# A step list written out by hand in place of a list scheduler, with row flags, gate exp and gelu table moved between engines

## The chip, the cores and the metric

The kernel runs on the 8 cores of one Trainium2 chip. Each core computes one of 8 sequences by itself, from inputs of its own (x and ctx) and weights that all cores share; the cores exchange nothing. The metric is the device time of the slowest core in microseconds. On each core, TensorE (PE) multiplies matrices, VectorE (DVE), ScalarE (ACT) and GpSimd (POOL) work on tiles, and SyncE (SP) issues transfers. Each engine runs its own instructions in order and waits on semaphores for the others.

## The reference

One sequence is 256 tokens of width 128, with a context of the same shape. Four decoder layers follow each other:

- Layer 0: self attention under a given mask, cross attention to ctx under a second mask, feed-forward of width 512, each with a residual and a layer norm. 16 heads of 8 columns. Masked scores are minus infinity, so a row with all keys masked comes out as NaN.
- Layer 1: causal self attention, then cross attention with key and row masks that come from the zeros of its input, with lengths read off the first row of scores; then a feed-forward of width 128.
- Layer 2: an encoder layer on ctx and a decoder layer with linear attention (features elu + 1, 8 heads of 16 columns). The decoder's second attention takes its keys and values from the encoder's result.
- Layer 3: self attention, cross attention to the normed ctx, then 8 experts of width 512 with gelu. A router gives each token its two best experts; their weights are a softmax over the two logits, which is 1/(1+e) and e/(1+e) with e = exp(second - first).

## The kernel before

The work is a list of 470 named steps. `program_steps` makes the entries: a kind, a name, a stream (0 for the decoder, 1 for the side work on ctx), and the steps it needs. `plan` then places them one at a time: of all steps that are ready by `needs` and by the pairs in `follows`, it takes the one with the least of start time less urgency less a bias by kind (`AHEAD`), with durations from the table `LASTS`. The result is one order of steps, and every engine issues its share of each step in that order. So a step's place in the list is its place in the queue of each engine that it uses, SP's and POOL's too.

Names: `a0` to `a5` are the six softmax attentions. In each, `q`, `ql`, `k`, `w` are queries, their low parts, keys, values; `qs0`, `qs1`, `ks0`, `ks1` stack the heads of groups 0 and 1; `m2/3` is the row maximum of head 3 of group 2 (PE scores, DVE reduction); `s2` splits a group's maxima in two bfloat16 parts on POOL (`neg_split`), `n2` turns them (`negatives`: PE, ACT, and for groups 2 and 3 a transfer by SP); `e2/3` recomputes the scores and takes the exp (PE, ACT); `v2`, `r2` multiply by the values and scale the rows (`values`, `out_rows`). In a2 and a3, `l` and `z` are the lengths. `o0t`, `o0` are the output projection; `n0s`, `n0` the statistics and the normalising of a norm; `h1`, `h2`, `x1`, `y1`, `x2`, `d0`, `d1`, `q3`, `q4`, `h3` turn its result for the next product (`turn`); `f0` to `f10` are its affine parts or blends; `p0` to `p10` add a bias on POOL. `le`, `ls` and `lc` are the encoder's, the decoder's self and the decoder's cross linear attention, each with `k`, `q`, `kv`, `o`, `t`; `ff0`, `ff1`, `ffe`, `ffd` are feed-forwards (`u` is the first half). `r`, `g`, `gt`, `mix0` to `mix8` are router, gates, turned gates and experts. `mb`, `masks`, `mn` are mask bits, turned masks and the NaN flags of fully masked rows; `c`, `cc`, `k3`, `e0` to `e2` turn or double tiles of ctx; `room1` to `room3` fill key tiles.

Two PSUM banks (`W`) are handed out in the order of the list: a step that needs one waits until the step two banks earlier has been read. Three banks hold maxima and three hold exps. Ahead of the steps of stream 0 named in `KEEP_WARM`, PE runs filler matmuls (10 before each `turn`, which are left out for the loads).

The row flags `mn` run on POOL from the raw masks: one comparison and eight halving products, then two scalings. The gate's exp runs on ACT, just ahead of the first gelu, which needs another function table. SP issues the five later weight loads and the broadcast rows behind `a0k`:

```python
                for st in steps:
                    if st.kind in kinds:
                        kinds[st.kind](st)
                    if st.name == "a0k":
                        load_rest(st)
```

Of the kernel before, what the change touches and what calls it, by code (L numbers as in the profile page):

```python
# [99 lines left out]


LASTS = {
    "load": [("DMA", 0.9), ("WAIT", 1.5)], "turn": [("PE", 0.25), ("ACT", 0.4)], "stats": [("DVE", 0.75), ("POOL", 0.7)],
    "normalise": [("DVE", 0.5)], "affine": [("POOL", 1.5)], "centre": [("DVE", 0.45)], "blend": [("DVE", 0.45)],
    "prebias": [("POOL", 0.75)],
    "mask_bias": [("DVE", 0.45)], "rowmask": [("DVE", 0.5)], "key_rows": [("PE", 0.25), ("DVE", 0.5)],
    "mask_keys": [("DVE", 0.6)], "mask_rest": [("DVE", 2.4)],
    "queries": [("PE", 0.6), ("ACT", 0.45)], "low": [("DVE", 1.3)], "nonzero": [("DVE", 0.5)],
    "keys": [("PE", 0.6), ("ACT", 0.45), ("DVE", 1.3)],
    "stack": [("PE", 0.65), ("DVE", 0.65)],  # L110
    "vals": [("PE", 0.6), ("ACT", 0.4)],
    "lengths": [("PE", 0.5), ("DVE", 1.8)], "no_keys": [("PE", 0.2), ("DVE", 0.4)],
    "maxima": [("PE", 0.22), ("DVE", 0.62)], "neg_split": [("POOL", 0.6)],
    "negatives": [("PE", 0.1), ("ACT", 0.3)],
    "exps": [("PE", 0.22), ("ACT", 0.48)], "values": [("PE", 1.05), ("DVE", 0.4)],
    "out_rows": [("PE", 0.22), ("DVE", 0.4)],
    "out_turn": [("PE", 0.25), ("ACT", 0.4)], "out_product": [("PE", 0.5), ("DVE", 0.35)], "addz": [("DVE", 0.3)],
    "up": [("PE", 1.0), ("ACT", 0.5)], "down": [("PE", 1.0), ("DVE", 0.35)],
    "lin_q": [("PE", 0.6), ("DVE", 0.35), ("ACT", 0.3), ("DVE", 0.35)],
    "lin_k": [("PE", 1.0), ("DVE", 0.35), ("ACT", 0.6), ("DVE", 0.35)], "lin_kv": [("PE", 0.6), ("DVE", 0.4)],  # L120
    "lin_out": [("PE", 0.8), ("DVE", 0.8)], "logits": [("PE", 0.3), ("DVE", 1.0), ("ACT", 0.3)],
    "gates": [("DVE", 1.2)], "gates_turn": [("PE", 0.3), ("ACT", 0.5)], "expert_bias": [("PE", 0.5), ("DVE", 0.4)],
    "expert": [("PE", 3.55), ("WAIT", -2.5), ("ACT", 2.4), ("DVE", 0.5)], "store": [],
    "double": [("DVE", 0.4)], "prepare": [("ACT", 1.0)], "mask_bits": [("DVE", 0.7)], "masks": [("PE", 0.9), ("DVE", 0.8)],
    "mask_nan": [],
}
TABLE_OF = {"exps": "Exp", "lin_q": "Exp", "lin_k": "Exp", "logits": "Exp", "expert": "Gelu"}
TABLE_LOAD = 1.3
HOP = 0.119

URGENCY = 0.0149

AHEAD = {
    "logits": -0.02, "neg_split": 0.58, "normalise": 0.87, "negatives": 0.13, "stats": 0.88, "prepare": -0.02,
    "double": 0.92, "expert": -1.37, "load": -1, "affine": 0.46, "addz": 0.25, "turn": 0.14, "lengths": 0.47,
    "up": 0.35}
LAG = 55.4


def hops_of(kind, p):  # L140

    hops = LASTS[kind]
    if kind in ("out_product", "down") and not (p.get("acc") or p.get("b2")):
        return hops[:1]
    if kind == "exps":
        pe = hops[0][1] + 0.21 * (p["mask"] in (0, 1)) + 0.21 * (p["g"] < PICKED_GROUPS)
        return [("PE", pe), *hops[1:]]
    if kind == "maxima" and p["mask"] in (0, 1):
        return [*hops[:1], ("DVE", 0.7)]
    if kind == "stack" and p["on"] == "act":  # L150
        return [hops[0], ("ACT", 1.3)]
    if kind == "stack" and p["on"] == "both":
        return [hops[0], ("ACT", 0.65)]
    if kind == "negatives" and p["g"] >= PICKED_GROUPS:
        return [*hops, ("DMA", 0.65), ("WAIT", 1.8)]
    return hops
# [140 lines left out]
def program_steps():  # L297
# [21 lines left out]
    def attention(n, w, bias, mask, lengths, needs, rows=(), with_keys=()):  # L319
# [60 lines left out]
        in_order(n)  # L380

    def in_order(n):

        order, issued = [], 0
        for i in range(-LEAD, HEADS + 4):
            g, k = divmod(i, GROUP)
            while issued < min(HEADS, i + 1 + (LEAD if i > 1 else FIRST_LEAD + max(i, 0))):
                order.append(f"m{issued // GROUP}/{issued % GROUP}")
                issued += 1
            if i >= 0 and k == 0 and g < GROUPS and g < PICKED_GROUPS:  # L390
                order += [f"s{g}", f"n{g}"]
            soon = (i + EARLY) // GROUP
            if (i + EARLY) % GROUP == 0 and 0 <= soon < GROUPS and soon >= PICKED_GROUPS:
                order += [f"s{soon}", f"n{soon}"]
            if 0 <= i < HEADS:
                order.append(f"e{g}/{k}")
            if i >= GROUP and k == VALUES_AT:
                order.append(f"v{g - 1}")
            if i >= GROUP and k == ROWS_AT:
                order.append(f"r{g - 1}")  # L400
        for before, name in zip(order, order[1:]):
            follows[n + name] = n + before
# [172 lines left out]

def plan():
# [3 lines left out]


    entries, follows = program_steps()
    own_time = {name: lasts(kind, p) for kind, name, _, p, _ in entries}
    followers = {name: [m for _, m, _, _, needs in entries if name in needs] for name in own_time}
    left = dict(own_time)
    changed = True
    while changed:
        longer = {name: t + max((left[m] for m in followers[name]), default=0) for name, t in own_time.items()}
        changed, left = longer != left, longer
    done, free, unplaced = {}, {}, list(entries)  # L590
    banks = {"wide": [0] * WIDE_BANKS, "maxima": [0] * MAX_BANKS, "exps": [0] * EXP_BANKS}
    count, steps, by, released, table = {}, [], {}, [], "Exp"
# [2 lines left out]
    def earliest(kind, p, needs):

        t = max((done[n] for n in needs), default=0)
        for what, banks_of in banks.items():
            if what == ("exps" if kind == "expert" else kind) or (what == "wide" and uses(kind, p)[1]):
                ahead = WIDE_BANKS if what == "wide" else MAX_BANKS if what == "maxima" else EXP_BANKS  # L600
                t = max(t, banks_of[-ahead])
        hops = hops_of(kind, p)
        return max(t, free.get(hops[0][0], 0)) if hops else t
# [3 lines left out]
    def bank_free(kind, p):

        wide = uses(kind, p)[1]
        return not wide or all(len(released) + len(wide) <= w + WIDE_BANKS for w in open_banks.values())  # L610

    while unplaced:
        ready = [e for e in unplaced if all(n in done for n in e[4]) and follows.get(e[1], e[1]) in {*done, e[1]}
                 and bank_free(e[0], e[3])]
        starts = {e[1]: earliest(e[0], e[3], e[4]) for e in ready}
        kind, name, s, p, needs = min(ready, key=lambda c: (
            starts[c[1]] - URGENCY * (left[c[1]] - LAG * c[2]) - AHEAD.get(c[0], 0)))
        unplaced = [e for e in unplaced if e[1] != name]
        t, read = starts[name], 0
        for engine, duration in hops_of(kind, p):  # L620
            if engine != "WAIT":
                t = max(t, free.get(engine, 0))
# [1510 lines left out]
```

## Time and profile before

| what | us |
|---|---|
| median of 3 runs | 323.88 (323.01 to 324.9) |
| profiled execution, its own time | 321.71 |
| span of its slowest core (1 of 0 to 7) | 319.9 |
| spans of all cores | 316.5 to 319.9 |
| PE busy | 257.6 (81%) |
| DVE busy | 171.1 (53%) |
| ACT busy | 123.6 (39%) |
| POOL busy | 54.2 (17%) |

The profile is one execution, seen on the slowest core. Its time is 1.8 us above the span, for what lies around the first and last instruction. Busy PE time counts filler matmuls and pipelined matmuls that overlap, so 81% is not the share of useful work.

### The profile page before, as it was taken

The numbers are of one execution on the slowest core, as the hardware profiler recorded it, in microseconds if no ns is written. First come the engines' busy times: TensorE is split into PE (matmuls) and PEld (weight loads), VectorE is DVE, ScalarE is ACT, GpSimd is POOL, SyncE is SP. The second block draws the span as 40 slices with busy tenths as digits, with TensorE's granted clock in tenths as the row PEclk, the third lists the DMA queues.
The fourth block names the chain that finished last, engine by engine and source line by source line (L and its number), as shares of the span: only waits on it lengthen the run. The fifth ranks groups of instructions, "written<-read, shape, count | busy, mean of one in ns | idle before, by whom it ended". The sixth has DMA issues, their size and how long they took to land. (4 is left out here: it accounts for less than half of the span.)

```text
span 319.9 us, 5172 instructions; the slowest of 8 cores (316.5 to 319.9 us)
## 1 busy us (share of the span) xinstructions
PE 257.6 (81%) x1777; PEld 157.5 (49%) x1777; DVE 171.1 (53%) x585; ACT 123.6 (39%) x252; POOL 54.2 (17%) x133
## 2 busy tenths in 40 slices
...
GB/s 144 44 204 342 81 2 47 136 3 1 22 4 42 142 3 0 29 132 0 3 12 12 2 0 1 0 2 42 141 1 0 27 0 3 1 0 2 0 0 18
DMA packets 10209, 13.15 MB, mean 41 GB/s; under 512 B 1104, under 2 KB 7368, under 8 KB 10056
## 3 DMA queue, kind: packets, MB, share of 16 engines
...
q8 instruction: 15, 0.25, 0.3%
q14 instruction: 10, 0.08, 0.1%
q10 hardware_dynamic: 144, 0.04, 0.1%
HBM read 10.27 MB, written 0.13 MB: 33 GB/s over the span
## 5 line engine op out<-in xcount | busy, mean ns | idle before, releaser
L1427 ACT ACTIVATE P<-ST 128x512 f32<-128x512 f32 (+1 forms) x96 | 52.3, 579 | 33.1 <-PE ST L1147 20.4
L959 PE MATMUL SA<-max_pick,identb 128*128 128x512 bf16 x154 | 39.3, 384 | 0.0
L1880 DVE TENSOR_REDUCE NEG<-SA 128x2 f32<-128x512 f32 x48 | 30.4, 683 | 5.6 <-PE SA L1101 5.6
L1101 PE MATMUL SA<-PK,PQ 128*128 128x256 bf16 (+1 forms) x96 | 19.0, 295 | 11.2 <-DVE NEG L1876 5.2
L1554 POOL TENSOR_TENSOR RS<-MV,minus_half 128x2 f32<-128x2 f32 x15 | 10.6, 705 | 101.0 <-DVE MV L1702 101.0
L1184 PE MATMUL W<-P,V 128*32 128x256 f32 (+1 forms) x384 | 24.9, 376 | 3.0 <-ACT P L1427 2.9
L1876 DVE CUSTOM_DVE_ANT_0 HB<-SA,mask_q 128x256 f32<-128x256 f32 x64 | 23.1, 420 | 4.7 <-PE SA L1101 4.3
L1885 DVE COPY OG<-W 128x256 f32<-128x256 f32 x24 | 10.2, 425 | 25.7 <-PE W L1184 25.7
L1584 POOL TENSOR_SCALAR HL<-NEG 128x8 bf16<-128x8 f32 x24 | 5.7, 236 | 101.8 <-DVE NEG L1880 58.3
L1306 PE MATMUL ST<-XT,EXPERT 128*128 128x256 f32 x64 | 19.5, 392 | 2.8 <-ACT HB L1484 2.0
L959 PEld LDWEIGHTS SA<-max_pick,identb 128*128 128x128 bf16 x154 | 15.3, 99 | 11.7
L1405 ACT ACTIVATE PQ<-W,ones_row 64x512 bf16<-64x512 f32 x20 | 13.6, 682 | 18.7 <-PE W L1045 18.5
L1484 ACT ACTIVATE HB<-ST,COL 128x256 f32<-128x256 f32 x32 | 15.0, 475 | 14.9 <-PE ST L1306 14.8
L1101 PE MATMUL SA<-SK,SQ 126*128 126x256 bf16 (+1 forms) x96 | 20.1, 314 | 0.0
L1129 PE MATMUL ST<-PQ,PK 128*128 128x256 bf16 x96 | 20.0, 288 | 0.0
L1312 PEld LDWEIGHTS W<-EXPERT,HB 128*128 128x128 f32 x128 | 18.8, 191 | 1.8 <-issue 0.3
L1312 PE MATMUL W<-EXPERT,HB 128*128 128x128 f32 x128 | 19.0, 275 | 0.2 <-issue 0.2
L2019 DVE SCALAR_TENSOR_TENSOR X<-W,G,X 128x128 f32<-128x128 f32 x16 | 4.9, 346 | 26.3 <-PE W L1312 26.3
L1433 ACT ACTIVATE MT<-W 128x256 bf16<-128x256 bf16 x24 | 8.8, 383 | 24.8 <-PE W L1158 16.5
L1147 PE MATMUL ST<-MT,max_pick 128*128 128x512 bf16 x40 | 17.0, 426 | 1.0 <-ACT MT L1433 0.8
L1101 PEld LDWEIGHTS SA<-PK,PQ 128*128 128x128 bf16 x96 | 7.8, 102 | 20.3 <-DVE NEG L1876 6.3
L1045 PE MATMUL W<-Q,select_q 128*128 128x256 bf16 x72 | 14.4, 347 | 3.3 <-issue 1.4
...
## 6 DMA issues: line engine op xcount, KB each, us to landing
...
```

The costliest lines, as they stand in the source:

```text
L959: pe.matmul(SA[0][:, :], identb[:, :], max_pick[:, :, :].rearrange("p j c -> p (j c)"), start=True, stop=True)
L1045: last = pe.matmul(bank[:, i * T:(i + 1) * T], select[:, part, 2 * st.g + i, :], parts[:, part, :], start=(part == 0 and i == 0), stop=(pa ...
L1101: last = pe.matmul(bank[:, at:at + n_keys], query[:, qt * 128:(qt + 1) * 128], key[:, 0:n_keys], start=True, stop=st.mask != "causal", ski ...
L1129: last = pe.matmul(bank[:, at:at + n_q], key[:, kt * 128:(kt + 1) * 128], query[:, first:SEQ], start=(kt == 0 and st.mask not in (0, 1)), ...
L1147: last = pe.matmul(bank[:, :].rearrange("p (k q) -> p k q", k=QT), max_pick[:, j, :], MT[:, g, :].unsqueeze(1).to_broadcast([128, QT, SEQ] ...
L1184: last = pe.matmul(bank[32 * j:32 * j + 32, first:SEQ], v[:, kt, at:at + PV_ROWS], P[:, *probs(g, j, kt * SEQ, SEQ - first)], start=(kt == ...
L1306: pe.matmul(ST[n % EXP_BANKS][:, 0:T], EXPERT[:, 0, e, c * 128:(c + 1) * 128], XT[0][:, :], start=True, stop=True).then_inc(prob_full, 1)
L1312: last = pe.matmul(bank[:, t * 128:(t + 1) * 128], HB[0][:, (e - 1) % 2, d, t * 128:(t + 1) * 128], EXPERT[:, 1, e - 1, d * 128:(d + 1) * ...
L1427: act.activation(P[:, *probs(st.g, st.k, 0, used)], ST[n % EXP_BANKS][:, 0:used], ACT.Exp, scale=ATTN_SCALE).then_inc(sem["prob"], 1)
L1484: act.activation(HB[0][:, st.e % 2, c, :], ST[n % EXP_BANKS][:, 0:T], ACT.Gelu, bias=col("M_fb1", st.e * CHUNKS + c)).then_inc(sem["prob"], 1)
L1876: ins = dve.tensor_tensor_reduce(out=masked_scores[:, 2 * (n % 2) + qt, :], in0=tile[:, qt, :], in1=mask_q[:, st.mask, qt, :], scale=1.0, ...
L1880: ins = dve.tensor_reduce(dst, tile, AX.X, ALU.max)
```

## The change

The scheduler, its durations and its `follows` pairs are gone. The order of the 470 steps is written out in `ORDER`; `plan` walks it and keeps the accounts of semaphores and banks as before. The list differs from the former order in many places: some steps of the side stream and of keys, values and stacks stand elsewhere, and inside the attentions `n1`, `n2`, `s`, `v` and exps are interleaved otherwise. The set of steps is the same.

Beside that: `mn` now needs `masks` and runs as eight one-column matmuls on PE, which sum the turned masks, and two DVE instructions; the POOL chain is gone. The gate's exp becomes a pow with base e on POOL. A one-column gelu on ACT stands behind the last exp of a5.

```diff
@@ program_steps
-    add("mask_nan", "mn", ["x"], 1)
     add("masks", "masks", ["mb"], 1)
+    add("mask_nan", "mn", ["masks"], 1)
...
+                if (n, e) == ("a0", 0):
+                    needs.append("mn")
                 add("out_rows", f"{n}r{e}", needs, attn=n, g=e, mask=mask, lengths=lengths)
@@ the order (parts of it)
+load0 x mb load1 a0w a0q a0ql a0k a0qs0 a0ks0 a0ks1 a0qs1 a0m0/0 a0m0/1 a0m0/2 room1 room2 a0m0/3 a0m1/0 a0m1/1
+masks a0m1/2 a0m1/3 a0m2/0 a0s0 a0n0 a0e0/0 a0e0/1 a0m2/1 a0m2/2 a0e0/2 a0s1 a0m2/3 a0e0/3 a0m3/0 a0m3/1 a0n1 a0e1/0
+a0s2 a0m3/2 a0e1/1 a0n2 a0m3/3 a0v0 a0e1/2 cc mn a0r0 a0e1/3 a0s3 a0n3 a0e2/0 a0e2/1 a0v1 p0 a0e2/2 c a0e2/3 a0r1
+a0e3/0 a0e3/1 a0e3/2 a0e3/3 a0v2 a0r2 a0v3 a0r3 a1k o0t o0 n0s n0 n12s h1 a1ks0 a1q f0 a1ql a1ks1 a1qs0 a1qs1 a1m0/0
+room3 a3w a1m0/1 a1m0/2 a1m0/3 a1m1/0 a1m1/1 a1m1/2 a1w a1m1/3 a1s0 a1n0 a1e0/0 a1m2/0 a1m2/1 a1e0/1 a1m2/2 a1m2/3
...
+n2s n2 e0 x1 f2 m0 k3 a2q a2ql a2k a2l a2qs0 a2ks0 a2ks1 a2qs1 p6 a2m0/0 a2m0/1 a2m0/2 a2m0/3 a2s0 a2m1/0 a2w a2m1/1
...
+a2e1/0 a2e1/1 a2m3/2 a2v0 a2m3/3 a2s3 a2e1/2 a2r0 a2e1/3 a2e2/0 a2n3 a2v1 a2e2/1 a2e2/2 lek a2e2/3 a2r1 a2e3/0
+a2e3/1 a2v2 a2e3/2 a2e3/3 a2r2 a2v3 a2r3 lekv z0 n3s n3 leq y1 f3 nz m1 a3x a3q a3ql a3l a3qs0 a3ks0 leo a3m0/0
+a3m0/1 a3qs1 a3m0/2 a3ks1 a3y let le n6s a3m0/3 a3s0 a3m1/0 a3m1/1 a3m1/2 a3m1/3 n6 a3n0 a3m2/0 a3e0/0 a3m2/1 a3m2/2
+a3s1 a3e0/1 a3e0/2 a3m2/3 a3m3/0 a3z a3m3/1 a3e0/3 a3s2 f6 a3m3/2 a3n1 a3m3/3 a3n2 a3e1/0 a3v0 a3e1/1 a3e1/2 a3e1/3
+a3s3 a3r0 a3n3 a3e2/0 a3e2/1 a3e2/2 a3v1 a5k a3e2/3 a3r1 a3e3/0 a3e3/1 a3e3/2 a3e3/3 a3v2 a3r2 a3v3 a3r3 z1 n4s n4
+a5ks0 f4 y2 ff1u p1 e1 ff1 n5s n5 p7 ffeu f5 x2 lsk lsq a5ks1 lskv lso ffe n7s n7 f7 lst ls n8s e2 n8 f8 d0 lck lcq
+p9 lckv lco lct lc n9s n9 f9 d1 ffdu p10 ffd n10s n10 f10 n11s n11 q3 a4q p4 a4ql a4k a4qs0 a4ks0 a4ks1 a4qs1 a4m0/0
...
@@ plan
+    for name in ORDER:
+        kind, name, s, p, needs = entry[name]
+        assert all(n in by for n in needs), name
@@ PE
+                def mask_nan(st):
+
+                    pe.wait_ge(sem["mask_turned"], by["masks"].end["mask_turned"])
+                    bank = wide(st.w)
+                    for m in range(2):
+                        for qt in range(QT):
+                            at = m * QT + qt
+                            for kt in range(QT):
+                                last = pe.matmul(bank[:, at:at + 1], mask_k[:, m, kt, qt * 128:(qt + 1) * 128],
+                                                 ones[:, 0:1], start=(at + kt == 0), stop=(kt == QT - 1),
+                                                 skip_group_check=True)
+                    last.then_inc(wide_full, 1)
@@ ACT
-                    act.activation(GE[:, :], GD[:, :], ACT.Exp).then_inc(sem["gate_exp"], 1)
...
+                    if st.name == f"a5e{GROUPS - 1}/{GROUP - 1}":
+                        act.activation(exp_loaded[:, :], q_fill[:, :], ACT.Gelu)
@@ POOL
+                    pool.tensor_tensor(GE[:, :], euler[:, :], GD[:, :], ALU.pow).then_inc(sem["gate_exp"], 1)
...
-                    pool.wait_ge(masks_loaded, 32)
-                    link(pool.tensor_scalar(mask_vis[:, :, :], mask_in[:, :, :], 0.0, None, ALU.is_equal))
-                    for width in (128, 64, 32, 16, 8, 4, 2, 1):
...
@@ DVE
+                    dve.tensor_scalar(nan, w[:, 0:2 * QT], ALL_MASKED, HUGE, ALU.is_le, ALU.mult) \
+                       .then_inc(sem["nan_read"], 1)
+                    dve.wait_ge(sem["nan_read"], st.end["nan_read"])
+                    dve.tensor_scalar(nan, nan, HUGE, 0.0, ALU.mult, ALU.mult).then_inc(sem["mask_nan"], 1)
```

The former order, where the prediction speaks of it: `a0q a0w a0ql a0k`; `o0 n0s c n0 a1k a1w h1 f0 a1q`; `a1m0/0 a1qs1 a1m0/1`; `a3k a3w` ahead of `f1 h2`; `k3 n3 lek y1 nz a3q m1 f3 a3x a3ql leq a3l`; `lekv` after `a3m0/2`; `z1 n4s leo n4 a5k`; `ff1 n5s let n5 le f5 n6s x2 n6`; `lso lst f6 ls n8s e1 n8 ffeu f8 p7 d0 lcq p9 ffe n7s a5ks0 n7 a5w f7 a5ks1 e2 lck lckv lco`; `p4 a4q a4w a4ql a4k`; `a5m0/0 a5qs1 a5m0/1`.

## Rows read from the trace of the kernel before

**Rows 1.** List of cores, the slowest: span, mean granted clock.

```profile
core 1: 319.9 us, clock 0.936
```

**Rows 2.** Timeline of POOL and DVE, 13 to 22 us: start, us, engine, line, instruction.

```profile
13.36 2.80 POOL L1591 TENSOR_SCALAR EXPERT<-HB 128x1024 f32<-128x1024 int32 x1
...
20.84 0.20 POOL L1599 TENSOR_SCALAR row_nan<-row_nan 128x4 f32<-128x4 f32 x1
21.11 0.24 POOL L1584 TENSOR_SCALAR HL<-NEG 128x8 bf16<-128x8 f32 x1
...
18.00 0.08 DVE L1876 DVE_READ_ACCUMULATOR2_ANT NEG<- 128x1 f32 x1
```

**Rows 3.** Timeline of PE, 6 to 35 us; in brackets idle and its releaser.

```profile
6.83 1.06 PE L1193 MATMUL W<-MAT,XT 128*128 128x128 f32 x4
...
34.18 0.39 PE L1129 MATMUL ST<-SQ,SK 128*128 128x256 bf16 x2 [1.05 <-DMA SQ<-MT]
```

**Rows 4.** Timeline of SP's queue, 15 to 34 us.

```profile
15.88 3.82 SPq L856 DMA_DIRECT2D MAT<-in_mats  x5
...
28.78 5.22 SPq L918 DMA_DIRECT2D SQ<-MT  x2
```

**Rows 5.** Windows: us, busy PE, PEld, DVE, ACT, POOL, clock, DMA share, GB/s.

```profile
24.00:32.00 8.00, 7.92 (x59) 4.58 (x58) 5.72 (x31) 3.73 (x8) 0.43 (x2) 0.87 1.01 341
...
176.00:184.00 8.00, 4.42 (x24) 2.67 (x25) 4.25 (x16) 1.18 (x3) 1.18 (x2) 1.00 0.01 2
...
256.00:264.00 8.00, 7.72 (x41) 4.16 (x40) 6.91 (x12) 3.27 (x7) 1.31 (x6) 0.65 0.00 0
```

**Rows 6.** Timelines of PE and DVE, 46 to 57 us.

```profile
46.99 2.32 PE L959 MATMUL SA<-max_pick,identb 128*128 128x512 bf16 x10
49.15 0.38 PE L984 MATMUL W<-identf,R 128*128 128x128 f32 x2
...
47.47 0.60 DVE L1711 TENSOR_SCALAR R<-R,MV,RS 128x128 f32<-128x128 f32 x2 [0.84 <-POOL RS L1554]
...
55.84 0.76 DVE L1854 TENSOR_SCALAR PQ<-W,ones_row 64x512 bf16<-64x512 f32 x1
```

**Rows 7.** Timelines of PE and DVE, 123 to 133 us.

```profile
123.69 1.13 PE L1193 MATMUL W<-MAT,ET 128*128 128x128 f32 x8 [0.83 <-DVE OT L1906]
...
132.54 0.40 DVE L1826 SCALAR_TENSOR_TENSOR NZ<-W,MROW 16x256 f32<-16x256 f32 x1
```

**Rows 8.** Timeline of PE, the linear attentions, 172 to 199 us.

```profile
172.41 0.38 PE L984 MATMUL W<-identf,R 128*128 128x128 f32 x2
...
178.51 0.73 PE L1260 MATMUL W<-KVB,LQ 128*128 128x136 f32 x4
...
183.69 1.10 PE L1216 MATMUL W<-ET,MAT 128*128 128x256 f32 x4 [1.49 <-DVE R L1722]
...
186.79 0.38 PE L984 MATMUL W<-identf,X 128*128 128x128 f32 x2
...
194.23 1.13 PE L1193 MATMUL W<-MAT,ET 128*128 128x128 f32 x8 [0.56 <-ACT ET L1368]
...
198.66 1.15 PE L1260 MATMUL W<-KVB,LQ 128*128 128x136 f32 x4
```

**Rows 9.** Timeline of ACT, a4's keys.

```profile
217.65 0.47 ACT L1375 ACTIVATE K<-W,COL 128x256 bf16<-128x256 f32 x1 [1.12 <-issue]
```

**Rows 10.** Timeline of ACT, 276 to 287 us, and POOL's group of pows.

```profile
276.51 0.47 ACT L1438 ACTIVATE XT<-W,COL 128x256 f32<-128x256 f32 x1 [3.14 <-PE W L1202]
...
283.08 1.28 ACT L1484 ACT_TABLE_LOAD   x1
284.38 1.74 ACT L1484 ACTIVATE HB<-ST,COL 128x256 f32<-128x256 f32 x4
...
L1554 POOL TENSOR_TENSOR RS<-MV,minus_half 128x2 f32<-128x2 f32 x15 | 10.6, 705 | 101.0 <-DVE MV L1702 101.0
```

More of the change, by code:

```diff
@@ L10 @@
 from contextlib import ExitStack
+import math
 import numpy as np
@@ L97 @@
         ("L3_bo", 128), ("L3_cbo", 128), ("L3_rb", 8)]
[L102 to L156, printed above, removed]
@@ L159, in lasts @@
-def lasts(kind, p):
-    return sum(t + HOP for _, t in hops_of(kind, p))
 def places(entries):
@@ L227, in uses @@
     if kind == "mask_nan":
-        return {"mask_nan": 1}, []
+        return {"nan_read": 1, "mask_nan": 1}, [("nan_read", 1)]
     if kind == "masks":
@@ L297, in program_steps @@
 def program_steps():
-    out, follows = [], {}
+    out = []
     def add(kind, name, needs=None, s=0, **p):
@@ L379, in attention @@
                 add("values", f"{n}v{e}", needs, attn=n, g=e, mask=mask)
[L380 to L402, printed above, removed]
     def norm(n, src, needs=None, s=0):
@@ L544, in program_steps @@
     add("store", "store", [f"mix{EXPERTS}"])
-    return out, follows
+    return out
 class Step:
@@ L573, in later @@
     return {n: max(a.get(n, 0), b.get(n, 0)) for n in {**a, **b}}
-def plan():
[L582 to L592, printed above, removed]
-    own = [{} for _ in range(STREAMS)]
[L595 to L603, printed above, removed]
-    open_banks = {}
[L607 to L622, printed above, removed]
-            if engine == "ACT" and TABLE_OF.get(kind, table) != table:
-                table, t = TABLE_OF[kind], t + TABLE_LOAD
-            t += duration
-            if engine != "WAIT":
-                free[engine] = t
-            t += HOP
-            if engine not in ("PE", "WAIT") and not read:
-                read = t
-        done[name] = t
-        n, wide = uses(kind, p)
-        if kind == "maxima":
-            banks["maxima"].append(t)
-        elif kind in ("exps", "expert"):
-            banks["exps"].append(t)
-        elif wide:
-            banks["wide"] += [read or t] * len(wide)
@@ new lines @@
+p9 lckv lco lct lc n9s n9 f9 d1 ffdu p10 ffd n10s n10 f10 n11s n11 q3 a4q p4 a4ql a4k a4qs0 a4ks0 a4ks1 a4qs1 a4m0/0
+a4m0/1 a4m0/2 a4w a4m0/3 a4m1/0 a4m1/1 a5w a4m1/2 a4m1/3 a4s0 a4n0 a4e0/0 a4m2/0 a4m2/1 a4m2/2 a4e0/1 a4m2/3 a4e0/2
+a4s1 a4n1 a4m3/0 a4e0/3 a4m3/1 a4m3/2 a4e1/0 a4s2 a4n2 a4e1/1 a4m3/3 a4v0 a4e1/2 a4e1/3 a4r0 a4s3 a4n3 a4e2/0 a4e2/1
+a4v1 a4e2/2 a4e2/3 a4r1 a4e3/0 a4e3/1 a4e3/2 a4v2 a4e3/3 a4r2 a4v3 a4r3 o4t o4 n13s n13 q4 p5 a5q a5ql a5qs0 a5qs1
+a5m0/0 a5m0/1 a5m0/2 a5m0/3 a5m1/0 a5m1/1 a5m1/2 a5s0 a5n0 a5m1/3 a5m2/0 a5e0/0 a5m2/1 a5s1 a5e0/1 a5m2/2 a5e0/2
@@ new lines @@
+a5e0/3 a5m2/3 a5s2 a5n1 a5m3/0 a5m3/1 a5m3/2 a5e1/0 a5n2 a5v0 a5m3/3 a5e1/1 a5e1/2 a5e1/3 a5r0 a5s3 a5n3 a5e2/0
+a5e2/1 a5v1 a5e2/2 a5e2/3 a5r1 a5e3/0 a5e3/1 a5e3/2 a5v2 a5e3/3 a5r2 a5v3 a5r3 o5t o5 n14s n14 h3 r g mix0 mix1 gt
+bias mix2 mix3 mix4 mix5 mix6 mix7 mix8 store
+""".split()
+def plan():
+    entry = {e[1]: e for e in program_steps()}
+    assert sorted(ORDER) == sorted(entry)
+    count, steps, by, released = {}, [], {}, []
+    own = [{} for _ in range(STREAMS)]
+    open_banks = {}
+    for name in ORDER:
+        kind, name, s, p, needs = entry[name]
+        assert all(n in by for n in needs), name
+        n, wide = uses(kind, p)
+        assert not wide or all(len(released) + len(wide) <= w + WIDE_BANKS for w in open_banks.values()), name
@@ L1317, in expert @@
                         last.then_inc(wide_full, 1)
-                kinds = {"turn": turn, "masks": masks, "key_rows": key_rows, "queries": queries, "keys": keys,
+                kinds = {"turn": turn, "masks": masks, "mask_nan": mask_nan, "key_rows": key_rows, "queries": queries, "keys": keys,
                          "vals": vals, "stack": stack, "lengths": lengths, "no_keys": no_keys, "maxima": maxima, "negatives": negatives, "exps": exps,
@@ L1466, in lin_q @@
                     feature_exp(st, 1)
-                def logits(st):
-                    act.wait_ge(sem["gate_diff"], st.end["gate_diff"])
-                    act.activation(GE[:, :], GD[:, :], ACT.Exp).then_inc(sem["gate_exp"], 1)
                 def gates_turn(st):
@@ L1555, in stats, with logits @@
                         .then_inc(sem["rstd"], 1)
+                def logits(st):
+                    pool.wait_ge(sem["gate_diff"], st.end["gate_diff"])
+                    pool.tensor_tensor(GE[:, :], euler[:, :], GD[:, :], ALU.pow).then_inc(sem["gate_exp"], 1)
                 def affine(st):
```

40 lines of the change are left out of this document (15 added, 25 removed).

## The prediction

> **What bounds the kernel now.** I read the list of cores first: the slowest core's span is 319.9 us at a mean granted clock of 0.936 [rows 1]; the profiled execution took 321.71 us, so 1.8 us lie around the span, and the median of the three runs shown, 323.88 us, is 2.17 us above this execution. My sum is made against 321.71 and then moved up by 2.17. About 0.5% (1.6 us) is what a measurement here can tell from no change.
>
> The chain of waits followed back from the end reaches only to about 192 us, so for the rest I read the timelines, engine by engine. No engine is full. The kernel is a relay: TensorE, VectorE, ScalarE and GpSimd work through the same step list, each in order, and time is lost where the head of one queue waits while ready work stands behind it. Five such places, in the order of the span, carry the forecast.
>
> **1. Start, attention a0: +2.0 us.** What the change removes: the row flags on GpSimd run from 13.36 to 21.04, and the first `neg_split` starts at 21.11, though VectorE had its last maximum at 18.08 [rows 2]. So 3.0 us of the first attention's start are GpSimd's queue. What it adds: eight one-column matmuls and two small VectorE instructions (0.2 us each, by the like GpSimd row of 0.20 [rows 2]; between nothing, in a wait, and 1 us on TensorE), well ahead of the first `out_rows`.
>
> But this gain has a lid. The heads of groups 2 and 3 need a 4 KB transfer of their maxima, and the first matmul of group 2 waited 1.05 us for it, to 34.18 [rows 3]. It was issued at 28.78, yet five matrices of the later stages (issued from 15.88 [rows 4]) and the broadcast rows stand before it on the same queue, and the transfer engines were full from 24 to 32 us (share 1.01, 341 GB/s [rows 5]). I read it as landing when this backlog has drained, however early it is issued. The change makes the drain later, not earlier: `a0w` now stands ahead of `a0q`, and those four matmuls took 1.06 us [rows 3]; SP copies Q's first part that much later, and its queue up to the matrices is full. I take +0.7. Then TensorE reaches group 2 some 3 to 5 us early and waits there. After such a gap the clock probably falls: 24 to 32 shows 0.87 and 256 to 264 shows 0.65, while 176 to 184, with TensorE busy 4.42 of 8 us, kept 1.00 [rows 5], so it is not certain. Some 3 us at 1.2 GHz would add 1.1; the turn of ctx, now inside a0, 0.2. Bounds: -2.9 (the transfer lands early) to +3.0.
>
> The Trainium skill (TensorE: Matmul & The Clock Gate, Part 1) says that the throttled state is the default and activity releases it. By that rule the long wait certainly costs the clock, and the term is an estimated +2.0 to +3.0; by the 176 to 184 row it may cost nothing, and the term is +0.9.
>
> **2. Norm gaps and the start of a1: -2.6 us.** Ahead of each `turn` of a norm stand ten filler matmuls, 2.32 us. Before `h1` they start only at 46.99, behind `a1k` and `a1w`; `h1` runs at 49.15, though VectorE ended the norm at 48.07 [rows 6]. With `a1k` moved ahead of `o0t` and `a1w` into a1, I gain 1.0. The pattern stands twice more: `h2` behind `a3w` (0.6) and `y1` behind `lek` (0.4). In a1 VectorE copies half of Q's second stack, 0.76 us at 55.84 [rows 6], between the first and the second head's maximum; now this lies before the first, where VectorE waits for TensorE. I take -0.6, after 0.2 for `a1ks0`, which now stands ahead of `a1q`. Bounds of the four: 0 to -3.3.
>
> **3. a2 and a3: +0.9 us.** `lek` (1.13 us of matmuls at 123.69 [rows 7]) leaves a gap and goes among a2's exps, where TensorE is nearly full: +1.4 with 0.2 for stacks that come in another order (0.2 to 2). In a3 `leq` no longer stands between the queries and the lengths, whose first VectorE instruction started only at 132.54 [rows 7], some 1.2 us after its neighbours allowed: -1.0. `leo`, `let`, `le` and two norm steps move in among a3's maxima, about 1.6 us of VectorE work, covered by what `lekv` and `leq` free there. If that cover is gone the maxima are late by 1.6. `a5k` inside a3 costs 0.7 of TensorE, and `n2` standing later saves 0.2. Together -0.5 (-1.5 to +1.6).
>
> **4. The linear attentions, the main term: -8.9 us.** Two streams meet here. The decoder's cross attention `lco` needs the encoder's keys `lck` and `lckv`, and these come last in a side chain ffe, n7, f7, e2. Now `lck` starts at 194.23 and `lco` at 198.66, while the main stream's `d0` was turned at 186.79 [rows 8]: 11.87 us for a step that has little to do. The new list moves `leo` to `f6` into a3, `e1` and `ffeu` into ff1, and `ffe` to `e2` into the gaps of `ls`. Then `lck` stands right behind `d0`. For d0 to `lco` I count the turn and its copy (0.4 + 0.4), `lck` 1.13, four feature passes of 0.42 with their hops, `lckv` and its masks, 4.7 us in all. The bound from a row: the same sequence for `ls`, with its turn on the path, takes from 172.41 to 178.51, 6.1 us [rows 8]. So -7.2 (at least -5.8 if nothing else is late).
> In addition `d0` itself moves: `ffeu` waits 1.49 us for a bank that the centring step holds, starts at 183.69, and pushes ten fillers in front of `d0` to 186.79 [rows 8]. With `ffeu` earlier and only the small turn `e2` there, `d0` is at about 185.1: -1.7. The cost: `ffe` (eight matmuls, about 1.1) fits while VectorE divides, and n7 and f7 (2.0 us of VectorE) run while TensorE has `lst` and `ls`, which sets the second norm back 0.6; this is in the 185.1. If the covers fail, `d0` is back at 186.8 or later. `a5ks0` and `a5ks1` lie in waits for features. Bounds of the pair: -4.4 to -9.8.
>
> **5. a4, a5: -1.7 us.** In a4 `a4k` no longer stands behind `a4w` (1.06 us for this shape [rows 3]); ScalarE reached K only at 217.65 after 1.12 us idle [rows 9]: -0.9. `n1` and `n2` are no longer back to back with a wait: -0.5. In a5 the second Q stack comes ahead of the first maximum: -0.3. Bounds -3.5 to +0.5.
>
> **6. Gate and first expert: -1.8 us.** Now ScalarE waits for the gate's difference, does the exp, and then loads the gelu table, 283.08 to 284.36, before the first gelu at 284.38; the four gelus end at 286.12 [rows 10], and expert 1's matmuls wait for all four. With the load behind a5's last exp, it runs in the 3.14 us in which ScalarE waits for `o5t` [rows 10]; 1.28 and a dummy activation of some 0.2 fit. The first gelu then follows its own matmuls at about 282.6; four gelus and the refilled bank take to about 284.4. The pow on GpSimd costs 0.70 (mean of 15 of this shape [rows 10]) where the exp took about 0.2; the gates are late by half a microsecond, but VectorE first needs them when expert 1's products are done, over 3 us later. If this cover were gone it would cost 0.5. If a later ScalarE function forced the exp table back, the 1.28 would return to the path: bounds -0.5 to -2.0.
>
> The Trainium skill (ScalarE: Activation LUTs, What ACT_TABLE_LOAD costs) prices a switch at about 2.66 us, drain included. Here the load took 1.28 and the gelu began 0.02 behind it [rows 10]. By the Trainium skill's price the term would be an estimated -3.2; by the rows it is -1.8.
>
> **The sum.** +2.0 - 2.6 + 0.9 - 8.9 - 1.7 - 1.8 = -12.1; 321.71 - 12.1 = 309.6 for an execution like the profiled one, and 311.8 beside the median.
>
> **Rivals.**
> *The transfer does not hold a0.* If the maxima's transfer passes the backlog, a0 starts 2.9 earlier and keeps it: 311.8 - 4.9 = 306.9. Against it stands the 5.4 us between its issue and the matmul behind it in the kernel before [rows 3, 4].
> *The side stream comes only half as early.* If ffe, n7 and f7 push `ls` by more than the 0.6 I count, or the work moved into a2 and a3 is not covered, half of the main term (4.5) goes: 316.3. For it: a2 and a3 are where TensorE and VectorE are fullest.
> *Slower: the low clock spreads.* The mean of 0.936 over 319.9 us means some 41 us at 1.2 GHz [rows 1]. If waits at the heads of the queues, the one in a0 first, make that 41 us more, work that takes half as long at 2.4 GHz costs 20 us more, about two thirds of it on the path: +13.7, and the time is 325.5. It decides from about 36 us more at the low level. Against it: the change takes idle out of the 190s.
> *The list changes little.* The steps are the same, and head-of-line waits could just move elsewhere: within 0.5% of 323.9. It needs the main term to vanish.
>
> **How the numbers follow.** Forecast 0.63, transfer passes 0.12, half the side stream 0.18, little change 0.03, slower 0.04. So faster 0.93, same 0.03, slower 0.04. The likeliest's own range, from the bounds of its smaller terms, is 308 to 315.5; with the first rival and the half case the range is 306 to 318.5, which leaves out the last two cases and the tails.
>
> **What would show it.** GpSimd without the 7.7 us of flags, first `neg_split` near 17; group 2's first matmul in a0 still near 34 to 35, behind a wait of several us (if it is before 32, step 1 is wrong); `lco` within 5 us of `d0`; one table load before `o5t`'s copy and the first gelu less than a microsecond after its matmul. The forecast is wrong if the stretch from the end of a3 to the start of a4 is not shorter by 6 us or more, or if a2 and a3 together grow by more than 3.

## The result, and the profile after

The changed kernel takes 304.73 us (median of 4 runs, 303.35 to 306.64) against 323.82 us (4 runs, 323.01 to 324.9): ratio 0.9411, 95% interval 0.9337 to 0.9486. The forecast was 311.8 with a range of 306 to 318.5: the sign and the main term hold, but the gain is larger than the range allowed.

The profiled execution took 305.23 us, 16.5 less than that of before. So 2.6 of the 19.1 us between the medians come from which executions happened to be profiled; the forecast, made for such an execution, was 309.6. What has to be explained there is 4.4 us. "Mean span" below is the mean of the eight cores' spans, over all executions of a kernel that are not in a slower state into which single executions fall: it went from 318.6 us (40 executions) to 300.4 (4 executions, 299.4 to 301.0).

List of cores of the changed kernel, the slowest (before: [rows 1]):

```profile
core 0: 303.4 us, clock 0.966
```

With 0.936 of 319.9 us before, some 41 us of the span were at 1.2 GHz; now it is 20.6. No term of the forecast stood for a fall. The table divides the span at the starts of TensorE's turns; "end" is the end of TensorE's last matmul. Each entry is the mean of the eight cores of the profiled execution, in us, and the low clock is given as time at 1.2 GHz (0 where nothing stands).

| from, to | forecast | before | after | change | low clock before, after |
|---|---|---|---|---|---|
| start, h1 (a0) | +1.0 | 48.61 | 51.62 | +3.0 | 6.4, 8.1 |
| h1, h2 (a1) | -1.2 | 35.65 | 34.10 | -1.6 | 1.7, 0 |
| h2, x1 | 0 | 8.57 | 8.68 | +0.1 | |
| x1, y1 (a2) | +1.0 | 32.97 | 32.33 | -0.6 | 2.6, 0 |
| y1, y2 (a3) | -0.5 | 38.43 | 35.98 | -2.5 | 9.4, 1.7 |
| y2, x2 | 0 | 6.49 | 6.58 | +0.1 | |
| x2, d0 | -1.7 | 14.64 | 12.47 | -2.2 | 1.3, 0 |
| d0, d1 (with `lco`) | -7.2 | 17.56 | 10.38 | -7.2 | 2.1, 0 |
| d1, q3 | 0 | 8.12 | 8.12 | 0 | |
| q3, q4 (a4) | -1.4 | 34.02 | 32.06 | -2.0 | 5.5, 5.0 |
| q4, h3 (a5) | -0.3 | 32.98 | 30.81 | -2.2 | 9.4, 3.8 |
| h3, end | -1.8 | 36.52 | 34.90 | -1.6 | 0, 0 |

The forecast's terms lie in these rows: the h1 part of step 2 beside step 1, the rest of step 2 in a1 and a2. The change follows the main term almost to the tenth; a0 is 2.0 worse than forecast, and every attention after it is better.

**Attention a0.** Timelines of the changed kernel: POOL's first `neg_split`; SP's queue with the five weight loads and the transfer of the maxima; PE's first matmul of group 2 (before: [rows 2 to 4]).

```profile
16.88 0.24 POOL L1486 TENSOR_SCALAR HL<-NEG 128x8 bf16<-128x8 f32 x1 [2.83 <-DVE NEG L1775]
...
16.52 3.30 SPq L744 DMA_DIRECT2D MAT<-in_mats  x5
...
25.53 3.84 SPq L806 DMA_DIRECT2D SQ<-MT  x2
...
36.59 0.61 PE L1030 MATMUL ST<-SQ,SK 128*128 128x256 bf16 x2 [8.46 <-DMA SQ<-MT]
```

GpSimd is free 4.2 us earlier, the transfer is issued 3.3 us earlier, and yet group 2 begins 2.4 us later, behind a wait of 8.46 us. No DMA packet of the maxima's size, 512 bytes, starts on this core between the issue at 25.53 and 34.13 us, and the last packets of the loads end at 34.62. The first of the next windows (us, busy PE, PEld, DVE, ACT, POOL, clock, DMA share, GB/s) shows the low clock in this wait and behind it, the others the starts of a2 and a3:

```profile
32.00:43.00 11.00, 6.30 (x34) 3.35 (x36) 0.76 (x3) 2.66 (x5) 0.72 (x1) 0.53 0.24 79
...
96.00:104.00 8.00, 5.53 (x35) 3.15 (x34) 5.65 (x18) 3.42 (x7) 2.13 (x3) 1.00 0.12 28
128.00:150.00 22.00, 15.96 (x117) 9.38 (x119) 19.92 (x52) 8.23 (x16) 3.52 (x10) 1.00 0.19 58
```

The same view of the kernel before, at its starts of a2 and a3:

```profile
96.00:104.00 8.00, 6.28 (x40) 3.88 (x40) 5.89 (x19) 3.58 (x7) 0.98 (x2) 0.79 0.17 42
126.00:150.00 24.00, 17.45 (x97) 10.74 (x95) 17.67 (x45) 7.06 (x13) 2.79 (x8) 0.79 0.19 53
```

In both stages 0.79 has become 1.00, though TensorE is hardly busier.

**Norm gap, linear attentions, a4's keys, gate.** PE at `h1` (before: [rows 6]) and from `d0` to `lco` (before: [rows 8]):

```profile
50.74 2.32 PE L847 MATMUL SA<-max_pick,identb 128*128 128x512 bf16 x10
53.54 0.50 PE L872 MATMUL W<-identf,R 128*128 128x128 f32 x2 [0.48 <-DVE R L1610]
...
183.32 0.39 PE L872 MATMUL W<-identf,X 128*128 128x128 f32 x2
183.54 1.41 PE L1094 MATMUL W<-MAT,ET 128*128 128x128 f32 x8
...
188.05 0.73 PE L1161 MATMUL W<-KVB,LQ 128*128 128x136 f32 x4 [0.47 <-DVE KVB L1860]
```

`h1` now waits for VectorE, behind its fillers. `lck` stands right behind `d0`, and `lco` follows `d0` by 4.73 us, where it was 11.87. ScalarE at a4's keys (before: [rows 9]) and at the end of a5, and GpSimd's pow for the gate (before: [rows 10]):

```profile
205.06 0.47 ACT L1276 ACTIVATE K<-W,COL 128x256 bf16<-128x256 f32 x1 [0.43 <-PE W L924]
...
258.54 1.28 ACT L1391 ACT_TABLE_LOAD   x1
259.83 0.20 ACT L1391 ACTIVATE exp_loaded<-q_fill 128x1 f32<-128x1 f32 x1
261.67 0.47 ACT L1339 ACTIVATE XT<-W,COL 128x256 f32<-128x256 f32 x1 [1.63 <-PE W L1103]
...
267.87 1.77 ACT L1379 ACTIVATE HB<-ST,COL 128x256 f32<-128x256 f32 x4 [1.24 <-PE ST L1207]
...
268.06 0.69 POOL L1457 TENSOR_TENSOR GE<-euler,GD 128x2 f32<-128x2 f32 x1 [3.05 <-DVE GD L1884]
```

The keys come 3.27 us behind `q3`'s turn, where it was 4.83. One table load lies in the wait for `o5t`, and the first gelu waits for its own matmul, which started at 267.16.

### The profile page after: what moved, and what is told of

Same layout as the page of the kernel before. It is cut to its first block and busy times, and to the rows that moved or that the text cites. A ratio compares the mean times of both kernels' runs of the same rounds, so it can differ in the third digit from the quotient of the medians.

```text
span 303.4 us, 5168 instructions; the slowest of 8 cores (298.4 to 303.4 us)
## 1 busy us (share of the span) xinstructions
PE 246.3 (81%) x1770; PEld 151.5 (50%) x1785; DVE 168.4 (56%) x588; ACT 121.9 (40%) x252; POOL 48.8 (16%) x123
## 5 line engine op out<-in xcount | busy, mean ns | idle before, releaser
L847 PE MATMUL SA<-max_pick,identb 128*128 128x512 bf16 x145 | 36.8, 379 | 0.5
L1779 DVE TENSOR_REDUCE NEG<-SA 128x2 f32<-128x512 f32 x48 | 29.6, 679 | 1.7 <-PE SA L1002 1.6
L1085 PE MATMUL W<-P,V 128*32 128x256 f32 (+1 forms) x384 | 25.7, 386 | 1.7 <-ACT P L1328 0.9
L1030 PE MATMUL ST<-SQ,SK 128*128 128x256 bf16 x96 | 17.6, 281 | 9.1 <-DMA SQ<-MT 8.5
L1002 PE MATMUL SA<-PK,PQ 128*128 128x256 bf16 (+1 forms) x96 | 17.2, 279 | 5.9 <-DVE NEG L1779 2.6
L1213 PEld LDWEIGHTS W<-EXPERT,HB 128*128 128x128 f32 x128 | 18.8, 191 | 1.8 <-issue 0.3
L1030 PE MATMUL ST<-PQ,PK 128*128 128x256 bf16 x96 | 19.1, 277 | 0.6 <-issue 0.5
L1002 PE MATMUL SA<-SK,SQ 126*128 126x256 bf16 (+1 forms) x96 | 17.6, 277 | 1.5 <-DVE NEG L1779 0.9
L1266 ACT ACTIVATE XT<-W,COL 128x256 f32<-128x256 f32 x9 | 5.1, 562 | 31.4 <-PE W L872 31.4
L1030 PEld LDWEIGHTS ST<-SQ,SK 128*128 128x128 bf16 x96 | 8.6, 101 | 15.9 <-DMA SQ<-MT 8.8
L1085 PEld LDWEIGHTS W<-P,V 128*32 128x32 f32 x384 | 10.6, 111 | 11.2 <-ACT P L1328 4.7
```

Source lines behind the costliest of these rows:

```text
L847: pe.matmul(SA[0][:, :], identb[:, :], max_pick[:, :, :].rearrange("p j c -> p (j c)"), start=True, stop=True)
L1002: last = pe.matmul(bank[:, at:at + n_keys], query[:, qt * 128:(qt + 1) * 128], key[:, 0:n_keys], start=True, stop=st.mask != "causal", ski ...
L1030: last = pe.matmul(bank[:, at:at + n_q], key[:, kt * 128:(kt + 1) * 128], query[:, first:SEQ], start=(kt == 0 and st.mask not in (0, 1)), ...
L1085: last = pe.matmul(bank[32 * j:32 * j + 32, first:SEQ], v[:, kt, at:at + PV_ROWS], P[:, *probs(g, j, kt * SEQ, SEQ - first)], start=(kt == ...
L1213: last = pe.matmul(bank[:, t * 128:(t + 1) * 128], HB[0][:, (e - 1) % 2, d, t * 128:(t + 1) * 128], EXPERT[:, 1, e - 1, d * 128:(d + 1) * ...
L1779: ins = dve.tensor_reduce(dst, tile, AX.X, ALU.max)
```

## The experiments

Three things are in dispute: what holds a0 (the "lid theory" is the forecast's: the maxima's transfer lands only when the loads ahead of it have drained); whether the clock or the order inside the attentions gave what the forecast lacked (clock theory and order theory); and whether the other terms are as large as their stages show. "Low clock" below is the mean of the eight cores in the profiled execution, up to TensorE's last matmul: 38.4 us before, 18.8 after. Changes by stage are means of the eight cores of the profiled executions, against the changed kernel where nothing else is said.

**All late loads behind the maxima (e1).**

```diff
-                    if st.name == "a0k":
+                    if st.name == "a0n3":
                         load_rest(st)
@@ load_rest: order of the loads
+                    load_mats(3), ROW, FC2B, load_mats(2), (4), (5), (6)
```

> The changed kernel, with the five later weight loads and the broadcast rows issued behind a0's last maxima transfer (a0n3) instead of behind a0k. Lid theory (the transfer of the maxima is held by the backlog of loads on its queue, and the 8.46 us wait and the low clock behind it follow from that): group 2's first matmul comes at 28 to 30 us in place of 36.6, the low clock of 10.2 us in a0 goes, and the time is 304.7 - 8 = 296 to 297 (range 294 to 299). Rival A (the wait has another cause, such as the transfer's own length or GpSimd's split): the first matmul of group 2 stays at 35 to 36 and the time at 304 to 306. Rival B (the later loads are late for o0 or the first affine): a0 is early, but o0t or h1 waits for a weight, and the time is 299 to 303.

Measured: 299.93 us, ratio 0.927 (0.9233 to 0.9307). On the slowest core group 2 started at 30.14 us without a wait, so the lid theory holds. Rival B came beside it: `o0`'s sum waited for the bias that GpSimd adds, and GpSimd for the rows. Timelines of POOL and DVE in e1:

```profile
44.32 0.72 POOL L1478 TENSOR_TENSOR X<-X,ROW 128x256 f32<-128x256 f32 x1 [15.79 <-DMA FC2B<-in_fc_bias]
...
45.13 0.42 DVE L1816 TENSOR_TENSOR R<-W,X 128x256 f32<-128x256 f32 x1 [3.75 <-POOL X L1478]
```

**Only four of the loads late (e5, and again as e9).**

```diff
@@ at a0k
+                    ROW, FC2B, load_mats(3)
@@ at a0n3
+                    for i in (2, 4, 5, 6):
+                        load_mats(i)
```

> As the run with the late loads, but only four of the five weight loads wait for a0's last maxima transfer; the broadcast rows, the small bias and the load with a0's output weights stay behind a0k. In the run with the late loads group 2's first matmul came without a wait at 30.14 us, but a0's output then stood 3.75 us for the rows. Lid theory with the rows in time: group 2's first matmul at 28 to 30, no wait of VectorE for the rows, h1 at 43 to 45 and 299.9 - 3.5 = 296 to 297. Rival: 2.5 MB ahead of the maxima are enough to hold them: first matmul at 31 or later, 298 to 301.

> The run with the split loads once more, beside the two that build on it: 296 to 297, whatever the theory.

Measured: 296.27 us, ratio 0.9192 (0.913 to 0.9254); again 296.27, 0.9161 (0.9119 to 0.9204). Mean start of group 2 28.64, of `h1` 42.76 us (after: 35.43 and 51.62). SP and PE on e5's slowest core:

```profile
17.54 0.36 SPq L744 DMA_DIRECT2D MAT<-in_mats  x1
28.85 3.84 SPq L809 DMA_DIRECT2D SQ<-MT  x2
32.73 2.76 SPq L744 DMA_DIRECT2D MAT<-in_mats  x4
...
31.27 0.38 PE L1033 MATMUL ST<-SQ,SK 128*128 128x256 bf16 x2
```

The transfer has only three issues of loads ahead of it, and TensorE no longer waits. So the backlog was the lid, and it cost the changed kernel 8.5 us. Whether the transfer would pass the loads on another queue was not tried.

**Row flags on GpSimd again, with the loads split (e11).** The former POOL chain of [rows 2] in place of the eight matmuls, behind `a0qs1`.

```diff
-a0qs1 a0m0/0 ... cc mn a0r0
+a0qs1 mn a0m0/0 ... cc a0r0
@@ POOL
+                    link(pool.tensor_scalar(mask_vis[:, :, :], mask_in[:, :, :], 0.0, None, ALU.is_equal))
+                    for width in (128, 64, 32, 16, 8, 4, 2, 1):
...
```

> The run with the split loads, with the row flags on GpSimd again (the former chain of a comparison and products, behind the stacks of a0) in place of the eight matmuls. With the loads out of the way a0 is no longer held by the transfer, so the flags' 3 us at the first neg_split count in full: first neg_split at 21, group 2's first matmul 3 us later than in the run with the split loads, 299 to 300. Rival (the flags are off the path with this list): within 1 us of 296.3.

Measured: 300.95 us, ratio 0.93 (0.926 to 0.9339), against 296.27 beside it. POOL and PE on its slowest core:

```profile
14.20 2.80 POOL L1484 TENSOR_SCALAR EXPERT<-HB 128x1024 f32<-128x1024 int32 x1
17.08 4.19 POOL L1487 TENSOR_TENSOR EXPERT<-EXPERT 128x512 f32<-128x512 f32 x8
...
21.95 0.24 POOL L1477 TENSOR_SCALAR HL<-NEG 128x8 bf16<-128x8 f32 x1
...
22.54 0.39 PE L1050 MATMUL W<-identb,HL 128*128 128x128 bf16 x2 [3.36 <-POOL HL L1478]
```

TensorE waits 3.36 us for the split, and group 2 starts 3.65 us later than in e9 (mean). With the lid off, moving the flags is worth 4.7 us between the medians, 3.7 of it in a0's stage; under the lid the next run, e4, shows none of it.

**The moves without the list (e4).** Only `ORDER` differs from the changed kernel: the former sequence, with `mn` ahead of `a0r0`.

```diff
-load0 x mb load1 a0w a0q a0ql a0k a0qs0 a0ks0 a0ks1 a0qs1 a0m0/0 ...
+load0 x load1 a0q a0w a0ql a0k a0qs0 a0ks0 a0qs1 a0ks1 mb a0m0/0 ...
```

> The changed kernel with the former order of steps written in its list (only the flags step mn stands ahead of a0r0, as the new list has it): the three moves between engines without the new order. Forecast's own terms: gate and gelu -1.8, a0 between -1 and +2.4 since the maxima's transfer holds it: 321 to 325. Rival (the moves are worth more than the list): below 316.

Measured: 322.58 us, ratio 0.9963 (0.9936 to 0.999). So nearly the whole gain comes only with the list. Stages from `h1` to `h3` are those of before within 0.4 us each, the low clock is 39.7 us, and only the last stage is short, 34.90 on every core. `h1` comes at 50.91 (before 48.61): flags that are done earlier gain nothing there.

**Former order inside a1 to a5 (e2).** Maxima, splits, turns, exps, values and row scalings fill the same places of the list in their former sequence; a4 as an example:

```diff
-a4m1/3 a4s0 a4n0 a4e0/0 a4m2/0 a4m2/1 a4m2/2 a4e0/1 a4m2/3 a4e0/2 a4s1 a4n1 a4m3/0 a4e0/3 ...
+a4m1/3 a4s0 a4n0 a4e0/0 a4m2/0 a4m2/1 a4e0/1 a4m2/2 a4m2/3 a4e0/2 a4m3/0 a4e0/3 a4m3/1 a4s1 a4n1 ...
```

> The changed kernel, with the maxima, splits, turns, exps, values and row scalings of a1 to a5 in the sequence that the former list had; all other steps keep their places. Order theory (the finer interleaving inside the attentions saves time at any clock): the stretches from first maximum to the last row scaling lose again what they gained in a1, a4 and a5 (0.6 to 0.8 and 1.1 us in each), so +4 to +6, 309 to 311. Clock theory (what the forecast missed is the low clock that left a1, a2 and a3, whose starts are unchanged here): low clock stays at about 20 us in all and the time within 1 us of 304.7.

Measured: 306.77 us, ratio 0.9482 (0.9434 to 0.9531), low clock 20.2. Neither theory alone: +2.0, half of what the order theory asked, at nearly the same clock. The interval overlaps that of the changed kernel, but the mean spans do not: 302.2 to 304.2 in its six executions against 299.4 to 301.0, 2.7 us more at the same low clock (17.9 and 18.0 us over all executions, worked out from each core's span and clock). By stage: a1 +0.2, a2 +0.2, a3 +0.7, a4 +0.8, a5 +0.5. The last stage is long on two cores only, with 9 us of low clock in it.

**Former starts of a1 to a5 (e7).**

```diff
-a1k o0t o0 n0s n0 n12s h1 a1ks0 a1q f0 a1ql a1ks1 a1qs0 a1qs1 a1m0/0 ... a1m1/2 a1w a1m1/3
+o0t o0 n0s n0 a1k a1w h1 f0 n12s a1q a1ql a1ks0 a1qs0 a1ks1 a1m0/0 a1qs1 ... a1m1/2 a1m1/3
...
-q3 a4q p4 a4ql a4k a4qs0 a4ks0 a4ks1 a4qs1 a4m0/0 a4m0/1 a4m0/2 a4w a4m0/3
+q3 p4 a4q a4w a4ql a4k a4qs0 a4ks0 a4qs1 a4m0/0 a4ks1 a4m0/1 a4m0/2 a4m0/3
```

> The changed kernel, with queries, keys, values and stacks at the starts of a1 to a5 in the former order (a1k and a1w ahead of h1, a3w ahead of h2, the second Q stack behind the first maximum, a4w ahead of a4k); inner order, side stream and a0 stay new. By the forecast's terms for these places (1.0 + 0.6 + 0.6 + 0.9 + 0.3, less 0.2) +3.2: 307 to 309, the low clock as in the changed kernel. Clock theory: the starts are where the low clock came from; it rises by 10 us or more and the time to 309 to 312.

Measured: 310.36 us, ratio 0.962 (0.9568 to 0.9672), low clock 26.9. So the starts are worth 5.6 us where the forecast's terms made 3.2, and the low clock rises by 8 us: the clock theory's time, with a slightly smaller rise than the 10 it asked. By stage: a1 +1.3, a2 +0.8, a3 +1.9, a4 +0.8, a5 +0.5, the norm ahead of `h1` about +0.8.

**Fillers in the kernel before (e3), and in the split version (e10).** Nothing but filler matmuls is added, 53 in e3 (the expectation miscounts them as 58) and 24 in e10.

```diff
+WARM_AT = {"a1q": 2, "a1qs0": 2, "a2q": 2, "a2l": 5, "a3q": 2, "leq": 7, "a3qs0": 4, "lskv": 5, "lck": 2, "lckv": 5,
+           "q3": 18, "a4q": 2, "a4k": 1, "a5q": 2, "a5qs0": 2, "a5qs1": 4}
-                    for _ in range(KEEP_WARM[st.kind]):
+                    for _ in range(WARM_AT.get(st.name) or KEEP_WARM[st.kind]):
```

> The kernel before, with 1 to 8 more filler matmuls in each of the waits of TensorE at the starts of a1 to a5 and in the linear attentions (58 in all, fewer than fill the waits); nothing else is changed. Clock theory: the low clock of 41 us falls to 25 or less, and at 0.3 us per us of low clock (the 7.6 us that the attentions gained beyond the forecast, against 20.6 us less low clock) the time falls by 4 to 6, to 318 to 320. Order theory: the low clock falls as well, but the waits are on other engines, and the time stays within 1.5 us of 323.8 or rises a little by the fillers.

Measured: 321.10 us, ratio 0.9936 (0.9903 to 0.9968), low clock 20.5. Core 1 of e3, the stretch shown of before above (0.79 there):

```profile
126.00:150.00 24.00, 20.27 (x128) 11.41 (x128) 18.30 (x43) 8.41 (x16) 1.77 (x7) 0.86 0.18 54
```

The order is that of before, so only the clock can have saved time. Against the kernel before, a3 is -1.5, a4 -0.8, a2 -0.5. But a5, where four fillers stand ahead of its second stack, grew by 1.2. The mean span is 316.6 us against 318.6: 2.0 less, where the clock theory asked 4 to 6 and the order theory at most 1.5. The clock theory's mechanism is shown in a2 to a4, with about half of its price or less after such costs.

```diff
+WARM_AT = {"m1": 5, "a3l": 3, "q3": 18, "a4q": 2, "a4qs0": 1, "a5q": 2, "a5qs0": 2, "a5qs1": 1}
```

> The run with the split loads, with more filler matmuls in the waits at the starts of a3, a4 and a5 (5 ahead of m1, 3 of a3l, 8 more of q3, 2 of a4q, a5q and a5qs0, 1 of a4qs0 and a5qs1). Clock theory at the price read from stages of one order (0.2 to 0.33 us per us of low clock): the low clock of 10.7 us, mean of eight cores, of which 10.2 lie in a3 to a5, falls to 5 or less, and the time by 1 to 1.5, to 295. Rival (fillers make the heads of a3 to a5 late, as in a5 of the warmed kernel before, where the stage grew by 1.2): 296 to 298.

Measured: 295.13 us, ratio 0.9131 (0.909 to 0.9173), beside 296.27 for e9. Cores of e10:

```profile
core 0: 289.4 us, clock 1.000
core 1: 291.0 us, clock 0.994
```

Against e9, a3 is 0.6 shorter, a4 0.8, a5 0.5; the low clock is 1.7 us against 12.4. The medians differ by 1.1 us as the clock theory said, but the two intervals overlap. The mean spans settle it: 290.0 to 291.8 in the six executions of e10, 292.0 to 293.3 in the six of e9, with 2.9 and 12.3 us of low clock over all executions. That is 1.7 us for 9.4. This and e5 are the fastest versions: both beat the changed kernel.

**Former linear stretch (e6).** `ORDER` from `z1` to `q3` as before, and the steps `leo`, `let`, `le`, `n6s`, `n6`, `f6`, `a5k` and `a5w` taken out of a3 and a4.

```diff
-... a5ks1 lskv lso ffe n7s n7 f7 lst ls n8s e2 n8 f8 d0 lck lcq p9 lckv lco
+... lskv lso lst f6 ls n8s e1 n8 ffeu f8 p7 d0 lcq p9 ffe n7s a5ks0 n7 a5w f7 a5ks1 e2 lck lckv lco
```

> The changed kernel, with the stretch from z1 to q3 in the former order: leo, let, le, n6, f6, a5k out of a3, ffeu, ffe, n7, f7, e2 and a5w behind d0 again. The forecast's main term: d0 to lco back at about 11.9 us, d0 1.7 later, so +8.9, less up to 1 us for the work that leaves a3: 312 to 314. Rival (the gain came with the inner order and the clock, the side stream only moved): below 309.

Measured: 312.37 us, ratio 0.9696 (0.963 to 0.9761). PE of e6 at `d0`, `lck` and `lco`:

```profile
184.28 0.38 PE L872 MATMUL W<-identf,X 128*128 128x128 f32 x2
...
192.88 1.16 PE L1094 MATMUL W<-MAT,ET 128*128 128x128 f32 x8 [0.47 <-ACT ET L1269]
...
196.70 0.73 PE L1161 MATMUL W<-KVB,LQ 128*128 128x136 f32 x4
```

`d0` to `lco` is 12.4 us again; by stage d0 to d1 is +6.9, x2 to d0 +1.9, and a3 -1.5 without the moved work.

**Gate's exp on ScalarE again (e8).**

```diff
-                    if st.name == f"a5e{GROUPS - 1}/{GROUP - 1}":
-                        act.activation(exp_loaded[:, :], q_fill[:, :], ACT.Gelu)
-                    pool.tensor_tensor(GE[:, :], euler[:, :], GD[:, :], ALU.pow).then_inc(sem["gate_exp"], 1)
+                    act.activation(GE[:, :], GD[:, :], ACT.Exp).then_inc(sem["gate_exp"], 1)
```

> The changed kernel, with the gate's exp on ScalarE again and without the early one-column gelu. Forecast's term: +1.8, 306 to 307, with a table load of 1.28 us between h3 and the first gelu. By the price of the Trainium skill (ScalarE: Activation LUTs, What ACT_TABLE_LOAD costs) it would be an estimated +3.2. Rival (the load is hidden by the first expert's matmuls): within 0.7 of 304.7.

Measured: 307.37 us, ratio 0.9539 (0.9482 to 0.9596), +2.6. ScalarE of its slowest core:

```profile
266.63 0.20 ACT L1373 ACTIVATE GE<-GD 128x2 f32<-128x2 f32 x1 [1.38 <-DVE GD L1883]
266.85 1.28 ACT L1385 ACT_TABLE_LOAD   x1
268.14 1.74 ACT L1385 ACTIVATE HB<-ST,COL 128x256 f32<-128x256 f32 x4
```

The last stage is 36.52 us again on five cores, +1.62. On the three others it is 38.18, with 3.4 us of low clock in it. The load is 1.28 us, and the whole move, load and exp together, is worth 1.62. The Trainium skill (ScalarE: Activation LUTs, What ACT_TABLE_LOAD costs) prices a switch at about 2.66 us, from which the estimated 3.2 came; the measurement decides against it.

## Why the prediction was wrong

**The step that failed** is what the forecast did with the clock. It counted low clock only in a0 (+1.1) and in a rival in which it spreads; that the new starts would take it out of a1 to a5 was no term. After a0 the low clock fell from 32.0 to 10.7 us. Its price can be read where only the clock differs. a5 has the same order in the changed kernel, e1, e5, e6 and e8, 40 core executions: 29.45 us on the 8 cores without low clock, 31.71 on the 15 with 6.8 us of it, 0.33 us per us. a3 and a4 (both without e6, whose list differs there) give 0.22 and 0.23 in the same way. Times the fall in each stage (0.33 in a5, 0.22 elsewhere) this is -1.8 in a5, -1.7 in a3 and -1.8 in the rest: -5.3. It is an estimate; at the 0.18 us per us that fillers bought back in e10, costs of their own included, it would be -3.8. The direction is shown both ways: fillers alone take a3 down by 1.5 (e3), and the former starts bring 8 us of low clock back (e7). The two conditions that the prediction named for being wrong did not occur, and neither looks at the clock.

**The order inside the attentions** had one term, the -0.5 for `n1` and `n2` in a4. e2 makes it 2.0 us in the time, 2.7 in the mean span and 2.4 over the stages, in a3, a4 and a5 above all.

**Step 1, a0: the mechanism was right, its size too small.** The maxima's transfer does hold group 2 until the backlog has drained. In the profiled executions group 2 started 1.8 us later (mean; 2.4 on the slowest core), where the later drain was put at 0.7, and the wait of 8.46 us on the slowest core was longer than the 3 to 5 expected. Part of this is the profiled execution of before: e3 has the same a0, and there group 2 starts at 34.47 and `h1` at 49.83 (33.65 and 48.61 in the kernel before). Over the profiled executions with either a0, group 2 starts 1.0 us later (before and e3 against after, e2, e6, e7 and e8), near the 0.7, and `h1` 2.0 later (without e7), where step 1 and the part of step 2 ahead of `h1` made +1.0. In the wait and behind it the clock is 0.53 for 11 us; the row of [rows 5] that kept 1.00 did not carry over. The Trainium skill (TensorE: Matmul & The Clock Gate, Part 1) says that the throttled state is the default; this row agrees.

**What held.** Step 4 was -9.4 by the table, forecast -8.9; `d0` to `lco` 4.73, forecast 4.7. Step 6 was -1.62 against -1.8. Step 2: from `o0t` to `h1` 5.54 became 4.32 us, a gain of 1.2 where 1.0 was forecast; from `o1t` to `h2` 5.10 became 4.35, a gain of 0.75 where 0.6 was forecast. Step 3 missed: a2 and a3 were forecast with +0.5 in their stages and gave -3.1. The work of `leo` to `f6` and `a5k` in a3 does cost 1.5 (e6), about the 1.6 named for the case that the cover of the first is gone; the gains by the clock and the inner order were larger.

In sum, after a0 the stages are 6.4 us better than forecast. Clock (3.8 to 5.3) and inner order (1.9 beyond the forecast's term) make 5.7 to 7.2 by these estimates. a0 is 2.0 worse in the profiled executions, which leaves the 4.4. How the two share within a2, whose stage also took in `lek`, was not separated. The rest of the miss, 2.6 us, is that the profiled execution of before lay below its median by 2.1 and that of the changed kernel above its own by 0.5.
